# Gated linear attention: values projected feature-major and turned back, ScalarE's normed rows ahead of the gates' sigmoids

### Which function is being tuned?

```python
x = x + gla(layernorm(x))

def gla(h):                       # K = V = 64
    q = h @ Wq + bq
    k = sigmoid(h @ Wk + bk)
    g = sigmoid(h @ Wg + bg)
    v = h @ Wv + bv
    def step(state, inp):
        q_t, k_t, g_t, v_t = inp
        state = state * g_t[:, :, None] + k_t[:, :, None] * v_t[:, None, :]
        return state, einsum('bkv,bk->bv', state, q_t)
    out = scan(step, state0, (q, k, g, v) over the tokens)
    return out @ Wo + bo
```

### Which lines change?

The values get the form of q, k and g: eight matmuls more in `project`, with Wv as weights and the features on the partitions, in the fourth part of psP. ScalarE adds the bias and copies them to vT, one 128x128 turn on TensorE (`turn_values`, between `levels` and `weighted`) puts the tokens on the partitions, and VectorE copies them to v instead of adding the bias. The eight value matmuls behind the output projection go. In ScalarE's body the sigmoids of a unit move from the end of one body to the next, behind the normed rows. The two loads of the broadcast bias of the values go.

```diff
@@ -98,8 +98,7 @@
         w_qkg = sb("g_w_qkg", [P, 3, DC, KV])
         w_v = sb("g_w_v", [P, DC, KV])
         w_o = sb("g_w_o", [KV + 1, D])
-        b_qkg = sb("g_b_qkg", [P, 3])
-        b_v = sb("g_b_v", [P, 2, KV])
+        b_qkgv = sb("g_b_qkgv", [P, 4])
         level_mask = sb("g_level_mask", [P, NEAR_W + P])
         mhalf = sb("g_mhalf", [P, 2])
 
@@ -119,6 +118,7 @@
         fac = {h: sb(f"g_fac{h}", [P, 2, 2 * (P // h)]) for h in (1, 2, 4, 8, 16, 32)}
         AL = sb("g_AL", [P, 2, 2, NEAR_W + P])
         near = sb("g_near", [P, 2, 2, 32])
+        vT = sb("g_vT", [P, 2, P])
         v = sb("g_v", [P, 2, 2, KV])
         oT = sb("g_oT", [KV + 1, 2, 2, P])
 
@@ -151,6 +151,7 @@
         hT_ps = sem("g_hT_ps")
         hT_done = sem("g_hT_done")
         proj_ps = sem("g_proj_ps")
+        vT_done = sem("g_vT_done")
         v_ps = sem("g_v_ps")
         q_done = sem("g_q_done")
         gates_done = sem("g_gates_done")
@@ -173,11 +174,9 @@
                 sp.dma_start(dst, src.rearrange("(c p) n -> p c n", p=P)).then_inc(w_dma, 16)
             sp.dma_start(w_o[0:KV, :], hbm["L0_attn_Wo"]).then_inc(w_dma, 16)
             sp.dma_start(w_o[KV:KV + 1, :], hbm["L0_attn_bo"].rearrange("(a n) -> a n", a=1)).then_inc(w_dma, 16)
-            sp.dma_start(b_qkg[:], hbm["attn_bias_cols"]).then_inc(w_dma, 16)
-            for r in range(2):
-                sp.dma_start(b_v[:, r, :], hbm["L0_attn_bv"].partition_broadcast(P)).then_inc(w_dma, 16)
+            sp.dma_start(b_qkgv[:], hbm["attn_bias_cols"]).then_inc(w_dma, 16)
             sp.dma_start(level_mask[:], hbm["level_mask"]).then_inc(w_dma, 16)
-        NW = 10 * 16
+        NW = 8 * 16
 
         block = ctx.enter_context(nc.Block())
 
@@ -259,14 +258,19 @@
                 need(eng, blk_done, 6 * (u - 1))
                 need(eng, X_done, u - 1)
                 for f in (2, 1):
-                    last = eng.activation(X[:, parity, f * P:(f + 1) * P], psP[:, f * P:(f + 1) * P], ACT.Sigmoid, bias=b_qkg[:, f:f + 1])
+                    last = eng.activation(X[:, parity, f * P:(f + 1) * P], psP[:, f * P:(f + 1) * P], ACT.Sigmoid, bias=b_qkgv[:, f:f + 1])
                 last.then_inc(gates_done, 1)
 
             def queries_of(u, parity):
                 eng.wait_ge(proj_ps, u + 1)
                 need(eng, L_ps, u - 1)
                 need(eng, X_done, u - 1)
-                eng.activation(X[:, parity, 3 * P:4 * P], psP[:, 0:P], ACT.Identity, bias=b_qkg[:, 0:1]).then_inc(q_done, 1)
+                eng.activation(X[:, parity, 3 * P:4 * P], psP[:, 0:P], ACT.Identity, bias=b_qkgv[:, 0:1]).then_inc(q_done, 1)
+
+            def values_of(u, parity):
+                eng.wait_ge(proj_ps, u + 1)
+                need(eng, v_ps, u - 1)
+                eng.activation(vT[:, parity], psP[:, 3 * P:4 * P], ACT.Identity, bias=b_qkgv[:, 3:4]).then_inc(vT_done, 1)
 
             def place_near(u, parity):
 
@@ -279,7 +283,7 @@
 
             def hT_of(u, parity):
                 eng.wait_ge(hT_ps, u + 1)
-                need(eng, v_ps, u - 1)
+                need(eng, proj_ps, u - 1)
                 eng.activation(hT[:, parity], psT[:].rearrange("p (c b t) -> p c b t", c=DC, b=2), ACT.Copy).then_inc(hT_done, 1)
 
             def outputs_of(u, parity):
@@ -292,7 +296,9 @@
                 if on(2):
                     norm_of(i + 2, parity)
                 if on(1):
+                    gates_of(i + 1, other)
                     queries_of(i + 1, other)
+                    values_of(i + 1, other)
                 if on(-1):
                     place_near(i - 1, other)
                 if on(2):
@@ -301,8 +307,6 @@
                     outputs_of(i - 1, other)
                 if isinstance(i, int) and i == -2:
                     eng.wait_ge(w_dma, NW)
-                if on(2):
-                    gates_of(i + 2, parity)
             run_skewed(eng, units, LEAD, TAIL, body, DRAIN)
 
         @block.vector
@@ -317,7 +321,7 @@
             def v_of(u, parity):
                 eng.wait_ge(v_ps, u + 1)
                 need(eng, O_ps, u - 1)
-                eng.tensor_tensor(v[:, parity], psV[:, 0:P].rearrange("p (b n) -> p b n", b=2), b_v[:], ALU.add).then_inc(v_done, 1)
+                eng.tensor_copy(v[:, parity], psV[:, 0:P].rearrange("p (b n) -> p b n", b=2)).then_inc(v_done, 1)
 
             def gated_query_of(u, parity):
                 eng.wait_ge(gates_done, u + 1)
@@ -422,21 +426,18 @@
                 eng.wait_ge(hT_done, u + 1)
                 need(eng, gates_done, u)
                 need(eng, q_done, u)
-                for f in range(3):
+                need(eng, vT_done, u)
+                for f in range(4):
                     for ch in range(DC):
                         for r in range(2):
-                            last = eng.matmul(psP[r * KV:(r + 1) * KV, f * P:(f + 1) * P], w_qkg[:, f, ch, :],
+                            last = eng.matmul(psP[r * KV:(r + 1) * KV, f * P:(f + 1) * P], w_qkg[:, f, ch, :] if f < 3 else w_v[:, ch, :],
                                               hT[:, parity, ch, r, :], start=ch == 0, stop=ch == DC - 1)
                 last.then_inc(proj_ps, 1)
 
-            def values(u, parity):
-                eng.wait_ge(hT_done, u + 1)
+            def turn_values(u, parity):
+                eng.wait_ge(vT_done, u + 1)
                 need(eng, v_done, u)
-                for r in range(2):
-                    for ch in range(DC):
-                        last = eng.matmul(psV[:, r * KV:(r + 1) * KV], hT[:, parity, ch, r, :],
-                                          w_v[:, ch, :], start=ch == 0, stop=ch == DC - 1)
-                last.then_inc(v_ps, 1)
+                eng.transpose(psV[:, 0:P], vT[:, parity], ident[:]).then_inc(v_ps, 1)
 
             def levels(u, parity):
                 eng.wait_ge(X_done, u + 1)
@@ -482,6 +483,8 @@
                     transposes(i + 2, parity)
                 if on(0):
                     levels(i, parity)
+                if on(1):
+                    turn_values(i + 1, other)
                 if on(-1):
                     weighted(i - 1, other)
                 if isinstance(i, int) and i == -2:
@@ -490,8 +493,6 @@
                     project(i + 2, parity)
                 if on(-1):
                     project_out(i - 1, other)
-                if on(2):
-                    values(i + 2, parity)
             run_skewed(eng, units, LEAD, TAIL, body, DRAIN)
 
 
@@ -2014,12 +2015,12 @@
 
     a = {k: np.asarray(v) for k, v in inputs.items()}
     rows = a["x"].shape[0]
-    names = ["x"] + [f"L0_attn_{n}" for n in ("Wq", "Wk", "Wg", "Wv", "Wo", "bv", "bo")]
+    names = ["x"] + [f"L0_attn_{n}" for n in ("Wq", "Wk", "Wg", "Wv", "Wo", "bo")]
     names += [f"L0_xattn_{n}" for n in ("Wq", "Wk", "Wv", "Wo", "bo")]
     names += [f"L0_ffn_{n}" for n in ("wq", "wk", "wv", "w1", "w2", "router_b")]
     out = {n: a[n] for n in names}
     out["router"] = a["L0_ffn_router_w"].reshape(D)
-    out["attn_bias_cols"] = np.stack([np.tile(a[f"L0_attn_b{n}"], 2) for n in "qkg"], 1)
+    out["attn_bias_cols"] = np.stack([np.tile(a[f"L0_attn_b{n}"], 2) for n in "qkgv"], 1)
     out["xattn_bias_cols"] = np.stack([a[f"L0_xattn_b{n}"].reshape(DC, P).T for n in "qkv"], 1)
     out["ctx_turned"] = a["ctx_1024"].reshape(rows // 2, 2, P, DC, P).transpose(0, 4, 3, 1, 2)
     out["ln_cols"] = np.stack([a[f"L0_ffn_ln{k}"].reshape(DC, P).T for k in (1, 2)], 1)
```

### What did one profiled run look like?

The page is one execution under the profiler, slowest core; times in us unless marked ns, Lnnn a source line. Parts: engine busy times, 40 slices in busy tenths (PEclk is TensorE's granted clock), DMA queues, the critical chain, the costliest instruction groups (busy, mean ns, idle before and its releaser), DMA issues. The chain is left out here.

```text
span 1713.7 us, 73725 instructions
## 1 busy us (share of the span) xinstructions
PE 1581.5 (92%) x27840; PEld 1263.9 (74%) x27840; DVE 1354.7 (79%) x2918; ACT 1227.7 (72%) x2753; POOL 841.5 (49%) x1742
## 2 busy tenths in 40 slices
PE   6999999997999999999999999999999966899997
PEld 5888888885777777777777777777777744778886
DVE  5899999994788888888888888888888874656554
ACT  3666666663888888888888888888888862567664
POOL 4566666662455555555555555555555544111101
PEclk8899999996999999999999999999999986899999
DMA  5540000000001111011111011110111124121221
GB/s 148 161 134 0 0 0 0 0 0 19 20 27 39 37 37 37 25 37 37 37 37 30 31 37 37 37 37 25 37 37 42 31 68 150 42 91 61 85 82 63
DMA packets 71421, 79.46 MB, mean 46 GB/s; under 512 B 8033, under 2 KB 61602, under 8 KB 71330
## 3 DMA queue, kind: packets, MB, share of 16 engines
q1 hardware_dynamic: 69794, 74.05, 14.1%
q0 software_dynamic: 1536, 4.10, 0.7%
HBM read 42.34 MB, written 35.92 MB: 46 GB/s over the span
## 5 line engine op out<-in xcount | busy, mean ns | idle before, releaser
L1061 DVE TENSOR_REDUCE a_nmax<-a_psM 128x8 bf16<-128x1024 f32 x256 | 312.0, 1219 | 106.9 <-PE a_psM L1211 105.5
L875 POOL TENSOR_TENSOR a_parts<-a_parts 128x512 f32<-128x512 f32 x128 | 162.3, 1268 | 240.6 <-ACT a_parts L987 240.6
L977 ACT ACTIVATE a_pT<-a_psE 128x1024 f32<-128x1024 f32 x256 | 252.4, 1061 | 4.9 <-PE a_psE L1238 4.9
L987 ACT ACTIVATE a_parts<-a_psO,a_half_rows 128x256 f32<-128x256 f32 x512 | 202.7, 494 | 71.7 <-DVE a_oT L1077 70.1
L1068 DVE RECIPROCAL a_rden<-a_parts 128x256 f32<-128x256 f32 x128 | 223.6, 1747 | 14.2 <-POOL a_parts L875 10.7
L1260 PE MATMUL a_psA<-a_w_o,a_oT 128*128 128x256 f32 x512 | 146.5, 409 | 29.2 <-DVE x_rows L1083 27.8
L341 DVE TENSOR_TENSOR g_X<-g_X,g_fac 128x256 f32<-128x256 f32 (+1 forms) x384 | 153.9, 401 | 0.8
L1230 PE MATMUL a_psE<-lent_q,a_kT 32*128 32x256 f32 x2048 | 146.6, 400 | 4.7 <-issue 1.9
L1250 PE MATMUL a_psO<-a_pT,a_v 128*32 128x128 f32 x4096 | 138.9, 276 | 8.0 <-ACT a_pT L977 6.1
L1260 PEld LDWEIGHTS a_psA<-a_w_o,a_oT 128*128 128x128 f32 x512 | 88.0, 191 | 65.7 <-issue 48.5
L1196 PE MATMUL a_psE<-lent_w,a_cT 128*128 128x256 f32 x512 | 130.1, 398 | 1.7
(11 more groups left out here) (227 smaller groups left out, 3692.3 us busy)
## 6 DMA issues: line engine op xcount, KB each, us to landing
x_rows<-in_x SPq DMA_DIRECT2D x64, 256.0 KB, 2.8
a_cT<-in_ctx_turned SPq DMA_DIRECT2D x64, 256.0 KB, 2.7
out_x<-x_rows SPq DMA_DIRECT2D x16, 1024.0 KB, 4.7
x_early<-x_rows SPq DMA_DIRECT2D x48, 260.0 KB, 2.9
x_late<-x_rows SPq DMA_DIRECT2D x16, 260.0 KB, 3.3
f_w<-in_L_ffn_w SPq DMA_DIRECT2D x2, 1024.0 KB, 11.2
f_work<-scratch_idx SPq DMA_DIRECT2D x1, 512.0 KB, 6.1
lent_w<-in_L_xattn_Wq SPq DMA_DIRECT2D x1, 256.0 KB
```

Of the source, the lines that this page charges most:

```text
L875: eng.tensor_tensor(parts[:, 0], parts[:, 0], parts[:, 1], ALU.add).then_inc(joined, 1)
L977: eng.activation(pT[:, r, 2 * pair:2 * pair + 2], psE[:, 2 * pair:2 * pair + 2].rearrange("p q (k t) -> p q k t", k=4), ACT.Exp).then_inc( ...
L987: last = eng.activation(parts[:, odd, what], psO[:, odd * 2 * P:(odd + 1) * 2 * P], ACT.Copy, scale=half_rows[:, half:half + 1])
L1061: eng.tensor_reduce(out, psM[:].rearrange("p q (k s) -> p q k s", k=4), AX.X, ALU.max, negate=True).then_inc(nmax_done, 1)
```

### How fast was the old version?

| what | value |
|---|---|
| time, median of 3 runs | 1717.68 us (1716.59 to 1722.8) |
| the profiled execution: its own time, its span | 1715.58 us, 1713.7 us |
| PE, PEld, DVE, ACT, POOL busy, of 50 us (250 to 300 us, in the linear attention) | 49.76, 44.10, 46.88, 32.16, 33.27 us |
| granted TensorE clock in that stretch, as a share of full speed | 1.00 |
| the same from 400 to 450 us (start of the cross attention): PE busy, clock | 38.24 us, 0.79 |

### Faster or slower?

New time over old: 1.0184, so slower.

The changed kernel takes 1747.92 us (median, 1745.97 to 1750.48) against 1717.13 us for the kernel before beside it: a ratio of 1.0184, 95% interval 1.0166 to 1.0202, 31 us slower. The prediction of 1756 us lay 8 us above, inside its range.

A forecast was written before the change was run, and what follows sets the result against it. A TensorE-VectorE loop through output projection, residual and last level was taken as the bound: 0.54 + 0.15 = 0.69 us growth, less slack, about 0.6 us over 64 units, 1718 + 38 = 1756 us, 8 in 10 between 1736 and 1768.

The forecast's parts named there:

- eight more projection matmuls: Between levels and output projection on TensorE: eight added matmuls take 0.54 us, as the 24 present ones take 1.62.
- a turn: Between levels and output projection on TensorE: one added turn takes 0.15 us, as four take 0.59.
- a slack below 0.1 us: Before the levels: 0.24 us less semaphore and issue cost, estimated under 0.1 us of slack against the loop's growth.
- the base: Steady gated-linear-attention phase: one unit of two batch rows takes 5.67 us, from one output projection to the next.
- 64 units of 0.6 us: Whole gated-linear-attention phase: about 0.6 us more in each of 64 units, 38 us in all.
- a place where TensorE would only wait: Behind the output projection: removing 0.94 us of value matmuls shortens TensorE's stream, not the loop, as TensorE would await VectorE.
- The opposite case: VectorE's order absorbs the residual's wait; TensorE's stream alone counts, 0.25 us less per unit, 1702 us; chance of faster 0.09.
- ScalarE's new order: ScalarE's normed rows go ahead of the sigmoids: frees the transposes earlier, with no time put on it.
- the transposes come earlier: Transposes after ScalarE's normed rows: they are freed earlier, which the loop does not need; no size given.
- room for the added copy: ScalarE and GpSimd: both have room for the added copy; no size given.

### Why was the prediction right, and where a step of it was not?

**The main cause.** The linear attention's unit grew from 5.73 us (mean) to 6.27 us, because the change lengthened a loop over two engines: output projection (TensorE), residual and last level (VectorE), levels, turn, weighting, projection, output projection (TensorE). Each of the two waits for the other once per unit, 0.9 us for VectorE and 0.85 us for TensorE. With only the residual moved behind the last level, which opens the loop, the changed kernel took 1718.75 us, a ratio of 1.0038 to the kernel before instead of 1.0184; the same move in the kernel before, where TensorE was busy for 49.76 of 50 us and this loop no longer than its stream, gave a ratio of 0.9974.

**The sum.** The prediction put eight more projection matmuls (0.54 us) and a turn (0.15 us) into the loop, 0.69 us, less a slack below 0.1 us. Measured: 0.44 us and 0.25 us, 0.69 us, less 0.10 us of slack, which takes the loop from 5.67 to 6.27 us. The two terms were off by 0.10 us in opposite ways: the matmuls came out cheaper than a third of the 1.62 us that 24 of them take, and a single turn dearer than a quarter of the 0.59 us that four take in a row. That the two errors cancelled was luck. What remained off was the base: 5.67 us was one unit, and the mean of before is 5.73, since from one output projection to the next it is 5.67 and 5.79 us in turn. So a unit lost 0.54 us and not 0.6. The first units of the phase and the last ones, where the pipeline fills and drains, lost less: from the first residual to the last it is 365.9 us before and 397.8 after, 31.9 us more, where 64 units of 0.6 us had been put at 38.

**What was taken out did not count.** The eight value matmuls behind the output projection (0.94 us) were said to leave a place where TensorE would only wait. It did: its busy time fell from 49.76 to 43.27 us in 50, and the time rose. The opposite case, in which the residual's wait is absorbed by VectorE and the time falls to 1702 us, did not come, as VectorE takes its work in the order of the code: in the changed kernel's trace the level ahead of the residual ended at 340.76 us (340.34 + 0.42) and GpSimd's last factor was there from 337.62, but the last level stood behind the waiting residual and started at 342.26. The Trainium skill, Perfetto Trace Analysis, section Tensor Engine Instruction, states that ScalarE, VectorE and GpSimd are strict first-in first-out engines; the trace agrees, with the 0.90 us before the residual and the last level right behind it.

**The step that failed.** The prediction dealt in passing with ScalarE's new order, the sigmoids of a unit behind the next unit's normed rows: the transposes come earlier, which the loop does not need, and ScalarE and GpSimd have room for the added copy. It gave no row for that room, and put the new order at nothing without pricing a path through GpSimd. Put into the kernel before by itself, the order cost 17 us (1729.61 us, ratio 1.0111): the sigmoids now stand behind normed rows that wait for GpSimd's rstd, and GpSimd takes the next rstd only behind the block products that need those sigmoids. That is a loop of 5.95 us a unit in the mean, on an engine that is busy for 64% of the time (160.52 of 250 us, 100 to 350 us). In the changed kernel it is hidden, being shorter than 6.27 us; with the residual moved behind the last level, the trace shows the unit at 5.93 us and the normed rows waiting for GpSimd. And the earlier transposes were needed by another loop: with the values changed and ScalarE's order left as before the kernel took 1761.01 us (ratio 1.0263, units of 6.37 and 6.48 us), as the turn and the longer projection then lie on a loop projection, sigmoids, normed rows, transposes, levels, turn, weighting, projection as well, 5.68 us before and 6.37 with them. So within the whole change the new order saved about 13 us (1761.01 to 1747.92). The prediction's time came out in spite of this step, because neither of these two loops sets the unit of the changed kernel: the one through GpSimd is shorter than 6.27 us, and the new order takes the other away.

**What stays open.** The split of the 0.69 us between matmuls and turn rests on the trace. With the value matmuls of the changed kernel put behind the output projection the stretch fell by the 0.44 us, but the time by 13 us only (1730.95 us), as the loop through GpSimd took over at 6.01 us; a run that put the turn behind the output projection brought VectorE's copy of the values into the loop and took 1931.06 us.

### What carries over to other kernels?

In a software pipeline over engines that work in order, look for the longest loop of waits: here it set the unit, and loops compete instead of adding up. The two halves of this change, the values' new form and ScalarE's new order, cost 47 and 17 us alone and 31 together. Before moving work, write down each loop through the place where it leaves and the place where it goes, the waits for buffers and an engine's own order among its links. Here the 0.94 us of matmuls saved outside the longest loop gave nothing, and the 0.69 us added inside it cost all but 0.1 us of slack, though TensorE was busy for 43.27 us of 50 only.

### What did the runs show that was not expected?

In the kernel before with ScalarE's new order alone, GpSimd's four steps for rstd and shift on 128x2 elements take 1.5 us from the first's start to the last's end (255.74 to 257.25), and the chain of small block products 2.7 us (252.96 to 255.66); with the waits on ScalarE between them this engine, 64% busy, holds the unit at 5.95 us. And the run with the turn behind the output projection lost twice: TensorE stood 2.2 to 2.4 us a unit, and its granted clock fell to 0.66 to 0.80 in 50 us stretches from 50 to 500 us, where it stood at 1.00 from 50 to 400 us in the changed kernel with 0.85 us of idle time a unit.
